# A state-space layer and a binarized feed-forward layer on eight cores: weights handed over with the contraction on the partitions, and the first unit in halves of its tokens

## What was changed

The host hands every weight over in another order (no arithmetic): B, C, w1 and w2 with the contraction index on the partitions, D and b2 repeated on 128 partitions, the three parameter vectors and b1 as columns. TensorE turns no weights any more; ScalarE takes the sign of a block straight out of its fp32 staging tile. The row means of the absolute values, which now run across partitions, are formed in parts: on VectorE (one reduction), on GpSimd (a multiplication with the signs, and foldings), or with an Abs on ScalarE; for the first layer small fp32 matmuls add over the partitions, for the second the sums are gathered in `a2rep` and two fp32 matmuls add them at the end. The first unit's `ffn1` runs for 256 of its tokens and then for the other 256, directly from `w2r`, which holds the signs of w1 first; its recurrence is split as well (`tail` with `lo`, `hi`). Its `ffn2` runs with the K blocks outermost over three tiles of tokens at a time, in step with the signs of w2, which overwrite those of w1 in `w2r`; the fourth tile follows. The staging tiles are the two `XS` slots 8 and 9, the three `w1r` tiles and four more slots, nine for w1 and five for w2. The last tile of the last unit is computed and stored in two halves of its columns. `NSLOT` goes from 7 to 10. The diff, cut:

```diff
-    d_w1 = nc.dram_tensor("w1", [HF, H], F32, kind="ExternalInput").ap()
-    d_w2 = nc.dram_tensor("w2", [H, HF], F32, kind="ExternalInput").ap()
+    d_w1 = nc.dram_tensor("w1t", [32, 128, 8 * 128], F32, kind="ExternalInput").ap()
+    d_w2 = nc.dram_tensor("w2t", [32, 128, H], F32, kind="ExternalInput").ap()
...
+        def way(j):
+            if j < 20:
+                return "GVGS"[j % 4]
+            if j < 32:
+                return "G" if j in (20, 22, 24, 26) else "V"
+            if j % 2 or j in (32, 36, 40):
+                return "V"
+            return "G" if j < 44 else "S"
...
             def load_w(j):
+                if 9 <= j < 32:
+                    spent(j - 9)
+                elif 32 <= j < 37:
+                    spent(j - 5)
+                elif j >= 37:
+                    spent(j - 5)
+                src = d_w1[j, :, :] if j < 32 else d_w2[j - 32, :, :]
...
+            def absin(j):
+                e.wait_ge(act_done, A_["wsgn", j])
+                if j < 32:
+                    e.tensor_tensor(stage(j), stage(j), w2r[:, j * 1024:(j + 1) * 1024], ALU.mult).then_inc(gp_done, 1)
...
+            def fold(j):
+                absin(j)
+                t = stage(j)
+                for n in (512, 256):
+                    e.wait_ge(gp_done, G_.n)
+                    e.tensor_tensor(t[:, 0:n], t[:, 0:n], t[:, n:2 * n], ALU.add).then_inc(gp_done, 1)
+                    G_.did()
...
+            def gather2(*js):
...
+                    e.tensor_tensor(t[:, 0:512], t[:, 0:512], t[:, 512:1024], ALU.add).then_inc(gp_done, 1)
...
+                    e.tensor_tensor(acc, acc, t[:, 0:256], ALU.add).then_inc(gp_done, 1)
...
-            def pump(n):
-                for j in range(wn[0], min(64, wn[0] + n)):
-                    e.wait_ge(*staged(j))
-                    s = stage(j)
-                    for h in range(2):
-                        four([s[:, (4 * h + k) * 128:(4 * h + k + 1) * 128] for k in range(4)], "w", j, h)
...
+            def a1_sums(*js):
...
+                        for k in range(8):
+                            mm = e.matmul(dst, stage(j)[:, k * 128:(k + 1) * 128], avg1[:, :], start=(k == 0),
+                                          stop=(k == 7), skip_group_check=True)
...
+            a1_sums(*range(15))
+            c_tile(0, 0)
+            c_tile(0, 1)
+            a1_sums(15, 16, 17)
+            t3(0)
+            t3(1)
+            for hb in range(32):
+                if hb == 4:
+                    a1_sums(18, 19)
+                if hb in (9, 18, 23):
+                    a1_sums(*range(20 + 4 * (9, 18, 23).index(hb), 24 + 4 * (9, 18, 23).index(hb)))
+                ffn1_half(0, hb)
+                if hb in (10, 14):
+                    c_tile(0, 2 + (10, 14).index(hb))
+            t3(2)
+            t3(3)
+            for hb in range(32):
+                ffn1_half(1, hb)
+                if hb in (14, 16, 18, 20):
+                    b_group(1, (14, 16, 18, 20).index(hb))
+            for hb in range(32):
+                if hb % 4 == 0:
+                    e.wait_ge(act_done, A_["wsgn", 35 + hb])
+                for m in (1, 2, 0):
+                    ffn2(0, m, hb)
+                if hb in (12, 15, 18, 21):
+                    c_tile(1, (12, 15, 18, 21).index(hb))
+            e.wait_ge(dve_done, V_["mix", 1, 3])
+            e.wait_ge(gp_done, G_["wabs", 62])
+            e.wait_ge(dve_done, V_["wabs", 63])
             for ng in range(2):
+                mm = e.matmul(ptw[:, ng * 512:(ng + 1) * 512], avg2[:, :], a2rep[:, ng * 512:(ng + 1) * 512],
                               start=True, stop=True)
...
             for hb in range(32):
+                ffn2(0, 3, hb)
+                if hb in (10, 14, 22, 26):
+                    b_group(2, (10, 14, 22, 26).index(hb))
...
+            def signs(*js):
+                for j in js:
+                    e.wait_ge(*staged(j))
+                    if j < 32:
+                        e.activation(w2r[:, j * 1024:(j + 1) * 1024], stage(j), AF.Sign,
+                                     saturate=False).then_inc(act_done, 1)
...
+                    if way(j) == "S":
+                        e.wait_ge(act_done, A_.n)
+                        e.activation(stage(j), stage(j), AF.Abs).then_inc(act_done, 1)
...
+        "w1t": np.ascontiguousarray(
+            arr(L0_ffn_w1).reshape(32, 128, 8, 128).transpose(0, 3, 2, 1)).reshape(32, 128, 1024),
+        "w2t": np.ascontiguousarray(
+            arr(L0_ffn_w2).reshape(4, 256, 8, 4, 128).transpose(2, 0, 4, 3, 1)).reshape(32, 128, 1024),
```

More of the change, by code:

```diff
@@ L259, in sp_program @@
[L259 to L263, removed]
+            e.dma_start(out=pv[:, 0:6], in_=d_par).then_inc(d_prm, 16)
+            load_xs(0, 0)
+            load_xs(0, 1)
+            e.dma_start(out=xl[0][:, 0:128], in_=d_id).then_inc(d_BC[3], 16)
@@ L296, in sp_program @@
[L296 to L312, removed]
+                            in_=d_B[:, h * 2048:(h + 1) * 2048]).then_inc(d_BC[0], 16)
@@ new lines, in sp_program @@
+            load_w(0)
+            load_w(1)
+            for h in range(2):
+                e.dma_start(out=bcF[:, 4096 + h * 2048:4096 + (h + 1) * 2048],
+                            in_=d_C[:, h * 2048:(h + 1) * 2048]).then_inc(d_BC[1], 16)
+            e.dma_start(out=xl[1][:, :], in_=d_D).then_inc(d_BC[2], 16)
+            e.dma_start(out=b1col[:, :], in_=d_b1).then_inc(d_bcol, 16)
+            for j in range(2, 64):
+                load_w(j)
+                if j >= 12 and j % 4 == 0 and j <= 28:
+                    keep_w1((j - 12) // 4)
+                if j == 32:
+                    keep_w1(5)
+                    keep_w1(6)
+                    load_xs(1, 0)
+                    load_xs(1, 1)
+                if j == 33:
+                    load_xs(1, 2)
+                    load_xs(1, 3)
+                if j == 36:
+                    keep_w1(7)
+                    for i in range(4):
+                        turn1(1, i)
+                if j == 44:
+                    e.wait_ge(dve_done, V_["ys", 0, 3])
+                    e.dma_start(out=b2rep[:, :], in_=d_b2).then_inc(d_BC[2], 16)
+                if j == 56:
+                    load_xl(2, 0)
+                    load_xl(2, 1)
+                if j == 58:
+                    turn3(1, 0)
+                    turn3(1, 1)
+                if j == 62:
+                    turn3(1, 2)
@@ L313, in sp_program @@
+            turn3(1, 3)
+            load_w1(9)
+            load_w1(10)
+            load_w1(8)
+            load_xl(2, 2)
+            load_xl(2, 3)
+            for i in range(4):
+                turn1(2, i)
             store(0, 0)
-            if NU > 1:
-                load_xs(1, 3)
-                turn3(1, 3)
             store(0, 1)
@@ L556, in ffn1, with ffn1_half, ffn2 @@
                 E_.did("f1", u, hb)
-            def ffn2(u, m, hb):
+            def ffn1_half(th, hb):
                 if hb == 0:
-                    if m == 0:
-                        e.wait_ge(act_done, A_["gelu", u, 29])
-                    if m >= 2:
+                    e.wait_ge(dve_done, V_["evac", "t3", 2 * th + 1])
+                if th == 0:
+                    e.wait_ge(act_done, A_["wsgn", hb])
+                if th == 0 and hb < 2:
+                    e.wait_ge(dve_done, V_["u", 0, hb])
+                elif hb < 2:
+                    e.wait_ge(act_done, A_["geluA", 30 + hb])
+                else:
+                    e.wait_ge(act_done, A_["geluA", hb - 2] if th == 0 else A_["gelu", 0, hb - 2])
+                t0 = th * (T // 2)
+                for k in range(8):
+                    mm = e.matmul(pb[hb % 2][:, 0:T // 2], w2r[:, hb * 1024 + k * 128:hb * 1024 + (k + 1) * 128],
+                                  n2fm[:, k * T + t0:k * T + t0 + T // 2], start=(k == 0), stop=(k == 7))
+                mm.then_inc(pe_done, 1)
+                if th == 0:
+                    E_.did("f1A", hb)
+                else:
+                    E_.did("f1", 0, hb)
+            def ffn2(u, m, hb, ngs=(0, 1)):
+                if hb == 0 and ngs[0] == 0:
+                    if m == (1 if u == 0 else 0):
+                        e.wait_ge(act_done, A_["gelu", u, 29])
+                    if u == 0:
+                        if m == 3:
+                            e.wait_ge(dve_done, V_["a2rep"])
+                        elif m:
+                            e.wait_ge(dve_done, V_["u", 1, 2 * m - 1])
+                    elif m >= 2:
                         e.wait_ge(dve_done, V_["evA", u, m - 2])
@@ new lines, in a1_sums @@
+            def a1_sums(*js):
+                for j in js:
+                    if j == 0:
+                        e.wait_ge(act_done, A_["evac", "t1", 0, 3])
+                        e.wait_ge(dve_done, V_["avg1"])
+                    elif j % 4 == 0:
+                        e.wait_ge(act_done, A_["a1c", j // 4 - 1])
+                    if way(j) == "V":
```

(166 more changed lines are left out.)

906 lines of the change are left out of this document (411 added, 495 removed).

## The computation

```python
# x: [16, 4096, 1024]; layernorm over the last axis, without scale and shift
def attn(x):                                   # P = 256 oscillators, two parts (t)
    Bu = einsum('blh,pht->blpt', x, B_mat)
    F  = concat([steps / S * Bu, steps**2 / S * Bu])
    xs = associative_scan(binary_operator, (M, F), axis=1)     # linear recurrence along l
    ys = xs[..., P:, :]
    Cy = einsum('blpt,hpt->blht', ys, C_mat)
    return Cy[..., 0] - Cy[..., 1] + x * D_vec

def binarize(w):                               # value: row mean of |w| times sign(w)
    return mean(abs(w), axis=1, keepdims=True) * sign(w)

def ffn(x):                                    # w1: [4096, 1024], w2: [1024, 4096]
    h = gelu(einsum('bsd,hd->bsh', x, binarize(w1)) + b1)
    return einsum('bsh,dh->bsd', h, binarize(w2)) + b2

x = x + layernorm(attn(layernorm(x)))
x = x + layernorm(ffn(layernorm(x)))
```

## Where the time went without the edit

| | |
|---|---|
| device time, three runs | 2183.26, 2223.53, 2465.16 us, median 2223.53 |
| profiled execution, span of the slowest core | 2177.3 us (the other cores 2169.9 to 2176.9); it has no other time on record |
| TensorE busy (matmul) | 2089.6 us, 96% |
| VectorE, ScalarE, GpSimd busy | 1245.5, 817.4, 376.9 us |
| chain of waits, by engine | PE 90%, DVE 4%, ACT 2%, issue 2%, DMA 1% |
| HBM read, written | 169.96 MB, 37.75 MB |

### One profiled run, no edit

One profiled execution on the slowest core, in us unless ns is written; L12 is line 12 of the kernel. 1 busy time (PEld: TensorE's weight loads), 2 busy tenths in 40 slices (PEclk: granted clock), 3 DMA queues, 4 the chain that ended last, 5 costly groups with the idle time before them and its releaser, 6 DMA issues.

```text
span 2177.3 us, 30336 instructions; the slowest of 8 cores (2169.9 to 2177.3 us)
## 1 busy us (share of the span) xinstructions
PE 2089.6 (96%) x9868; PEld 978.3 (45%) x9868; DVE 1245.5 (57%) x1977; ACT 817.4 (38%) x1016; POOL 376.9 (17%) x776
## 2 busy tenths in 40 slices
PE   4679999999999999999999999999999999999997
PEld 3445544444444444444444444444444444444443
DVE  7725884664747475564748466474747556473403
ACT  6777525143342515233241514334251523324230
POOL 1110212121211212121121212121121212111100
PEclk9889999999999999999999999999999999999999
DMA  8758524333332414334341433333242433422210
GB/s 255 240 152 259 160 58 145 78 127 91 112 97 74 148 51 145 78 117 103 107 111 39 155 78 127 92 112 97 73 149 51 145 78 116 112 83 68 68 39 39
DMA packets 184283, 241.14 MB, mean 111 GB/s; under 512 B 133016, under 2 KB 133182, under 8 KB 183872
## 3 DMA queue, kind: packets, MB, share of 16 engines
q1 hardware_dynamic: 184128, 239.21, 36.8%
HBM read 169.96 MB, written 37.75 MB: 95 GB/s over the span
## 4 chain that ended last, share of the span: by engine, by line
PE 90%; DVE 4%; ACT 2%; issue 2%; DMA 1%; SPq 1%; POOL 0%; DVEq 0%; POOLq 0%; ACTq 0%
PE pb L553 40%; PE pc L571 38%; PE pc L524 5%; PE pb L506 4%; PE pt L472 2%; DVE raw L949 1%; ACT xs L701 1%; DVE raw L951 1%; DMA wst<-w 0%; SPq L244 0%; DVE xs L1051 0%; ACT gel L707 0%; PE pc L506 0%; DVE pool L1043 0%; PE pt L465 0%
## 5 line engine op out<-in xcount | busy, mean ns | idle before, releaser
L553 PE MATMUL pb<-n2fm,w1r 128*128 128x512 bf16 x4096 | 907.2, 381 | 7.6 <-ACT gel L772 6.3
L571 PE MATMUL pc<-w2r,gel 128*128 128x512 fp8e4 x4096 | 896.0, 379 | 0.0
L553 PEld LDWEIGHTS pb<-n2fm,w1r 128*128 128x128 fp8e4 x4096 | 401.5, 98 | 490.4 <-issue 18.7
L571 PEld LDWEIGHTS pc<-w2r,gel 128*128 128x128 bf16 x4096 | 400.8, 98 | 483.6 <-issue 0.6
L772 ACT ACTIVATE gel<-pb,b1col,a1col 128x512 bf16<-128x512 f32 x512 | 396.9, 776 | 472.7 <-PE pb L553 471.9
L742 ACT ACTIVATE pool<-pool,rsn 128x1024 f32<-128x1024 f32 x128 | 158.1, 1235 | 806.9 <-POOL rsn L374 806.9
L369 POOL TENSOR_SCALAR te<-mv 128x1 f32<-128x1 f32 x256 | 103.7, 405 | 1702.6 <-DVE mv L955 1665.8
L1064 DVE TENSOR_TENSOR pool<-pc,a2rep 128x1024 f32<-128x1024 f32 x64 | 78.2, 1221 | 398.5 <-PE pc L571 398.0
L372 POOL TENSOR_TENSOR rsn<-te,mhalf 128x1 f32<-128x1 f32 x256 | 167.7, 655 | 38.6 <-POOL te L369 1.2
L1043 DVE TENSOR_TENSOR pool<-pc,n1tm 128x1024 f32<-128x1024 f32 x64 | 78.4, 1224 | 141.3 <-PE pc L524 140.8
L1051 DVE TENSOR_TENSOR xs<-xs,pool 128x1024 f32<-128x1024 f32 x64 | 78.4, 1225 | 100.4 <-ACT pool L742 99.2
(11 more groups left out here) (118 smaller groups left out, 1048.5 us busy)
## 6 DMA issues: line engine op xcount, KB each, us to landing
w1r<-scr_w SPq DMA_DIRECT2D x128, 512.0 KB, 3.5
xs<-x SPq DMA_DIRECT2D x64, 512.0 KB, 7.3
out<-xs SPq DMA_DIRECT2D x64, 512.0 KB, 3.0
xl<-x SPq DMA_DIRECT2D x60, 512.0 KB, 5.2
gel<-w SPq DMA_DIRECT2D x32, 512.0 KB, 6.2
wst<-w SPq DMA_DIRECT2D x24, 512.0 KB, 6.3
scr_w<-xs SPq DMA_DIRECT2D x8, 512.0 KB, 6.5
pool<-w SPq DMA_DIRECT2D x8, 512.0 KB, 5.2
```

Of the source, the lines that this page charges most:

```text
L553: mm = e.matmul(pb[hb % 2][:, :], w[:, k * 512 + hbq * 128:k * 512 + (hbq + 1) * 128], n2fm[:, k * T:(k + 1) * T], start=(k == 0), stop=(k ...
L571: mm = e.matmul(pcm[m % 2][:, ng * 512:(ng + 1) * 512], gel[:, hb * T + m * 128:hb * T + (m + 1) * 128], w2r[:, hb * H + ng * 512:hb * H + ...
```

## On the chip

Change in run time: +2.8%.

The kernel became slower: 2,243.2 and 2,243.35 us after, 2,178.58 and 2,183.26 before; the ratio is 1.0285, with a 95% interval of 1.026 to 1.0309, or about 62 us. Two other executions of each kernel were longer (2,223.53 and 2,465.16 us before, 2,342.01 and 2,567.63 after, the last two with a lower TensorE clock on one or both dies), and executions of that kind are left out of every comparison here. The forecast was 2,094 us, faster.

What follows compares the result with a forecast made beforehand. It took TensorE alone as the bound afterwards, with weight loading as the start's floor: 200 us to the last sign + 1,865 matmuls + 10 stalls + 13 end = 2,088 us span, plus 6 gives 2,094 us, between 2,066 and 2,138.

Steps and rivals of the forecast that it cites:

- the turns leave TensorE and what comes instead is small: Start-up on TensorE: fp32 turns costing 64 us in two groups go; added column sums with four output columns are small.
- the loads are the floor and all signs are done at 200 us: Up to the second layer's last sign: about 46 MB at 255 GB/s, 181 us, taken as 200 with sign work and stalls.
- the forecast one of 2,088: Whole-kernel span: 200 + 1,865 + 10 + 13 = 2,088 us.
- the K blocks outermost let TensorE work during the signs: First unit, before the last sign: with the halves, lets TensorE have done 576 large matmuls, 124 us.
- the halves help: First unit split in halves: with K blocks outermost, lets TensorE have done 576 large matmuls, 124 us, by the last sign.
- What follows the last sign: After the last sign: 8,640 large matmuls, 1,865 us, about 10 us of stalls, and 13 us of end.
- 10 us of stalls: Behind the last sign: about 10 us of stalls around the late scale row and the first evictions.
- The end behind the last matmul: Chain behind the last matmul: 13 us, a little less for its halves.
- the 6 us added from span to time: Whole kernel: 6 us more as time than as span, from 2,183.26 lowest against 2,177.3 of span.
- The way to the other side: Start-up: GpSimd's 1024-wide operations free staging tiles late, last sign near 300 us, time 2,190 us; within 2% given 0.09.

## Afterwards

### Why the prediction was wrong

**The main cause.** The sums of |w1| and |w2| moved to the engine that was busiest at the start, and grew. Before, a row of weights lay in one partition, so one instruction gave its sum: an Abs with accumulation on ScalarE for 48 of 64 blocks (63.4 us with the reading out), one reduction of 1.22 us on VectorE for the other 16 (19.5 us). With the contraction on the partitions a sum takes several steps: on VectorE reductions of about 1.9 us with additions behind them (70 us), on GpSimd multiplications of 2.0 to 2.3 us with foldings (85 us), on TensorE 274 small fp32 matmuls (54.8 us), and on ScalarE only 15.9 us. VectorE, which at the start also builds the recurrence, is then busy for 51.3 of 55 us (54 to 109 us) and 49.8 of 54 us (218 to 272 us), and the layer-norm statistics for which ScalarE waits, ahead of its signs, stand in its queue. With all of the absolute values and the waits on them left out, the kernel takes 2,161.7 to 2,165.7 us instead of 2,243.2, 78 to 82 us less. That is more than the whole loss of 62. The kernel before was not run without its own sums, so what they had cost there is not known, and this kernel's lead over it (0.84%) compares one without sums with one that has them. Nor is the loss split in full: GpSimd's part for w1 brings about 9 us, VectorE's part for w2 20 to 25, and the rest, with VectorE's part for w1 and TensorE's column sums in it, was not left out piece by piece.

**That the turns leave TensorE and what comes instead is small: mis-sized.** They left, 79 us of fp32 turns in four groups, 64 in the two that the forecast read. But the column sums that replace them are busy for 54.8 us (29.7 + 17.6 + 7.5), about 0.2 us for a matmul of four columns. TensorE's busy time is 2,089.6 us before and 2,081.2 after, where the trace lacks some of the matmuls.

**That the loads are the floor and all signs are done at 200 us: this is the step that failed.** They were done at 325.0, and these 125 us are most of the 153 by which the span of 2,241.4 us exceeds the forecast one of 2,088. The forecast added up bytes, 46 MB at 255 GB/s, and put nothing on VectorE, although the page before showed it at 43.6 of 55 us in the second stretch and the change gave it a reduction for about half of the blocks. The DMA engines were busy for 0.39 to 0.56 of the time between 54 and 327 us. With w2's staging tiles handed back as soon as the sign was taken and the work on the absolute values kept, the waits of ScalarE for loads fell from 17.6 to 0.8 us and the time stayed at 2,241.4 to 2,242.5.

**Even without the absolute values 200 us was out of reach.** In the kernel without them the last sign ended at 243 us. Two things hold it. Signs of w2 overwrite those of w1 and wait for the second half of the first layer, so the first came at 145.6 us. And for 30 us between 146 and 243 us ScalarE waited for the scales of layer-norm steps that stand ahead of signs in its in-order queue, fed by TensorE's C tiles, VectorE and GpSimd. A kernel with these steps behind the signs was not tried, so that this order would give those 30 us back is argued, not shown.

**That the K blocks outermost let TensorE work during the signs: right.** With the K blocks innermost again, behind the last sign, the kernel takes 2,265.3 to 2,267.9 us, so that part gains about 23 us, even though it delays the last sign by 13. **That the halves help: wrong.** With the first layer in one piece the kernel takes 2,236.2 to 2,239.9 us, 3 to 7 less than after; that is hardly clear of the noise, but a gain from the halves is excluded.

**What follows the last sign: the matmuls right, the stalls mis-sized.** The forecast put 8,640 large matmuls behind the last sign, 1,865 us, and 10 us of stalls. The trace has about 8,660 weight loads for them behind 325.0 us, nearly the same count. But from there to the end of the last matmul at 2,231.9 us it takes 1,906.9 us, 32 more than 1,875. Some 26 us of it are waits of TensorE, the longest 10.5 us for a transposed tile of the next unit and 9.6 us for a step of VectorE on the next unit's C tiles. The end behind the last matmul went from about 13 to 9.5 us, and the 6 us added from span to time were 1.8 here (2,243.2 less 2,241.4).

**The way to the other side was named, with the wrong cause.** The forecast had it that GpSimd's 1,024-wide operations take several us each and bring the last sign near 300 us and the time to 2,190. They take 2.0 to 2.3 us. They still do harm, by another way: an operation of VectorE on two SBUF tiles takes 2.2 us beside one of them and 0.42 alone. Moving GpSimd's part for w1 to ScalarE, with its folding left to TensorE's column sums, brought 2,232.4 to 2,240.0 us. With VectorE's part for w2 left out alone the kernel took 2,218.6 to 2,223.0: 20 to 25 us for about 46 us of its time. The rest did not arrive at the end; meanwhile ScalarE's waits for layer-norm scales grew from 41.8 to 56.7 us.

### What to carry to other kernels

When a layout is turned so that one engine is relieved, ask what else the old layout made easy, and on which engine: here each row's sum lay along the free axis and took one instruction, mostly on ScalarE, and the new one took several, on the engine that was busiest at that point among others. A floor from bytes is only a floor; add up each engine's new work for the stretch in question, and compare it with its busy time there, before the bytes are believed. A wait for a load behind a staging tile can be the shadow of the engine that frees the tile: give the tile back early, and see whether the wait goes or only moves.

### What the runs showed of the hardware

**A reduction over the strided axis costs more.** Absolute values of 128x1024 fp32 reduced to one column took 1.218 us on VectorE (before), and to 128 or 256 columns, through a view with a step, 1.88 to 1.93 us (means of the groups, after).

**A GpSimd operation can hold VectorE up fivefold.** In the timeline of after, VectorE and GpSimd:

```profile
77.25 0.43 DVE L1178 TENSOR_TENSOR a2rep<-a2rep,gG 128x256 f32<-128x256 f32 x1
77.26 2.28 POOL L426 TENSOR_TENSOR xs<-xs,w2r 128x1024 f32<-128x1024 f32 x1 [13.84 <-ACT w2r L805]
77.59 2.23 DVE L1181 TENSOR_TENSOR a2rep<-a2rep,gG 128x256 f32<-128x256 f32 x1
```

The VectorE operation begun at 77.59 us ends at 79.82, 0.28 us behind GpSimd's (79.54), and not 0.42 us after its own start. A reduction is not held up: one that began at 36.16 us, with a GpSimd multiplication beside it from 36.32 us on, took 1.95 us, where the mean is 1.90. The Trainium skill states it so in "SBUF — State Buffer", section "SBUF: two separate sides": the port pair that both share is an exclusive lock for the whole instruction, wanted by a VectorE operation with two SBUF inputs when GpSimd's reads SBUF; and in that page's section "Who interferes with whom", `tensor_reduce` never contends on trn2. Both agree with these rows.

**The clock was low while TensorE ran matmuls of four columns.** From 54 to 109 us of after it ran matmuls for 33.0 of 55 us, 133 of 149 with four columns, and was granted 0.53 of its clock, close to the lower of its two levels, 1.2 GHz. In the same stretch of before, with fp32 turns for the most part, it was busy for 35.1 us and was granted 0.87. The first `ffn1` matmuls behind it show what the lower level costs (16 in 3.57 us, 0.22 us each), and later ones the price at the upper level (24 in 2.88 us, 0.12 each):

```profile
112.05 3.57 PE L671 MATMUL pb<-n2fm,w2r 128*128 128x256 bf16 x16 [1.19 <-DVE n2fm L1126]
...
139.08 2.88 PE L671 MATMUL pb<-n2fm,w2r 128*128 128x256 bf16 x24
```

The small matmuls are not the only reason: in the kernel without absolute values, which has none of them, the same stretch was at 0.66 (TensorE busy for 23.1 us) and the first 16 `ffn1` matmuls took 3.57 us as well; the next stretch was at 1.00. No run here isolates what the clock cost in all. A small matmul costs by the clock too: 16 of them take 3.54 us at 76 us of after, at a granted clock of 0.50, and 32 of them 3.63 us at 108 us of the kernel with GpSimd's part for w1 moved, at 1.00.
